# Six layers on one core: grouped square roots, three single banks for each score pass, and an output bias multiplied in on TensorE

## The diff under test

Five things are edited. The first pass gets three banks instead of two, and the second three single banks instead of two double ones. A unit of the second pass is one bank instead of two, so that a quad has 16 exponentials instead of 8 in the rotary layer and 11 instead of 6 in the causal one, and `probs` has eight halves instead of four buffers. The square roots of up to four items are one ScalarE operation: the items 0 to 3, 4 to 7, 8 to 11, 12 to 14, and 15 alone. The output bias is no longer added by GpSimd; behind each of the four output products of an item TensorE adds a product of a row of ones with the bias row. In the query-softmax layer the residual addition moves from the end of a step into the next one, behind the normalisation there, which makes five stages of four.

```diff
+ROOTS = 4
+def root_group(n, items):
+    first = n - n % ROOTS
+    last = min(first + ROOTS, items) - 1
+    if last == items - 1:
+        return (n, n) if n == last else (first, last - 1)
+    return first, last
...
-        second = [(kt, pair, 512, 512) for kt in range(4) for pair in ((0, 1), (2, 3))]
+        second = [(kt, (j,), 512, 512) for kt in range(4) for j in range(4)]
...
-    second = [(kt, pair, (4 - kt) * 128, 512) for kt in (0, 1) for pair in ((0, 1), (2, 3))]
-    second += [(2, (0, 1, 2, 3), 256, 256), (3, (0, 1, 2, 3), 128, 128)]
+    second = [(kt, (j,), (4 - kt) * 128, 512) for kt in (0, 1) for j in range(4)]
+    second += [(2, (0, 1), 256, 256), (2, (2, 3), 256, 256), (3, (0, 1, 2, 3), 128, 128)]
...
-            s_at = [0.04, 0.20, 0.36, 0.50, 0.66, 0.82]
+            s_at = [0.03, 0.11, 0.19, 0.27, 0.35, 0.43, 0.50, 0.57, 0.66, 0.74, 0.83]
...
-            s_at = [(i + 0.20) / 8 for i in range(8)]
+            s_at = [(i + 0.20) / 16 for i in range(16)]
...
-        at(t0 + (0.82 if n else 3.30), "turn", n, 0, 4)
...
-        at(r + 2.25, "mroot", n)
-        at(r + 2.65, "madd", n)
+        lo, hi = root_group(n, 2 * seqs)
+        if n == hi:
+            at(r + 2.25, "mroot", n)
+            for i in range(hi - lo + 1):
+                at(r + 2.65 + 0.4 * i, "madd", lo + i)
...
-    probs = [sb(f"probs{i}", [P, 1024]) for i in range(4)]
+    probs = [sb(f"probs{i}", [P, 512]) for i in range(8)]
...
-    FIRST, SECOND, SUMS, MISC = 0, 2, 6, 7
+    FIRST, SECOND, SUMS, MISC = 0, 3, 6, 7
...
-            if i == 4:
-                if b == 0:
-                    g.wait_ge(misc_free, uses_of_misc("bias", n))
-                g.tensor_tensor(xs, xs, over(bias[layer(n)][:], 1, 4), ALU.add).then_inc(bias_added, 1)
...
-            act.wait_ge(m_total_ready, n + 1)
-            act.activation(m_total, m_total, ACT.Sqrt).then_inc(m_length_ready, 1)
+            lo, hi = root_group(n, items)
+            act.wait_ge(m_total_ready, hi + 1)
+            some = spare[:, 16 + 4 * (lo % ROOTS):20 + 4 * (hi % ROOTS)]
+            act.activation(some, some, ACT.Sqrt).then_inc(m_length_ready, hi - lo + 1)
...
-            if U >= 2:
-                pe.wait_ge(max_free, U - 1)
+            if U >= 3:
+                pe.wait_ge(max_free, U - 2)
...
-            if u >= 2:
-                pe.wait_ge(scores_free, u - 1)
+            if u >= 3:
+                pe.wait_ge(scores_free, u - 2)
...
-                last = pe.matmul(misc4[:, t, :], oT[:, t, :], weight(n, "wo")[:], start=True, stop=True)
+                pe.matmul(misc4[:, t, :], oT[:, t, :], weight(n, "wo")[:], start=True, stop=False)
+                last = pe.matmul(misc4[:, t, :], core["keep_kq"][0:1, :], bias[layer(n)][0:1, :],
+                                 start=False, stop=True)
...
-    MEASURE, PROJECT, SCORE, SUM = range(4)
+    MEASURE, PROJECT, SCORE, SUM, ADD = range(5)
...
                 apply(v, n, xn[p], tiles(X, n, per), p).then_inc(xn_ready, 1)
+            if on(ADD):
+                n, p = s - ADD, (par - ADD) % 2
+                xs = tiles(X, n, per)
+                v.wait_ge(out_ready, n + 1)
+                v.tensor_tensor(flat(xs), flat(xs), ps[:, OUT + p, :], ALU.add).then_inc(out_free, 1)
...
-            if on(SUM):
-                n, p = s - SUM, (par - SUM) % 2
-                xs = tiles(X, n, per)
-                v.wait_ge(out_ready, n + 1)
-                v.tensor_tensor(flat(xs), flat(xs), ps[:, OUT + p, :], ALU.add).then_inc(out_free, 1)
-        run_steps(v, items, 4, step, before=1)
+        run_steps(v, items, 5, step, before=1)
```

More of the change, by code:

```diff
@@ L234, in attention_stream @@
     spare = core["X1"]
-    m_xn, m_total = spare[:, 0:4], spare[:, 4:8]
-    m_xT = spare[:, 8:12].rearrange("p a c -> p (a c)")
-    m_squares = [spare[:, 12 + 4 * i:16 + 4 * i].rearrange("p a c -> p (a c)").rearrange("p (t c) -> p t c", t=2)
+    m_xn = spare[:, 0:4]
+    m_xT = spare[:, 4:8].rearrange("p a c -> p (a c)")
+    m_squares = [spare[:, 8 + 4 * i:12 + 4 * i].rearrange("p a c -> p (a c)").rearrange("p (t c) -> p t c", t=2)
                  for i in range(2)]
-    angle, turns = [spare[:, 20 + 2 * i:22 + 2 * i].rearrange("p a c -> p (a c)") for i in range(2)]
+    m_total = [spare[:, 16 + 4 * i:20 + 4 * i] for i in range(ROOTS)]
+    angle, turns = [spare[:, 28 + 2 * i:30 + 2 * i].rearrange("p a c -> p (a c)") for i in range(2)]
     m_stats = sb("m_stats", [P, 4, 6])
@@ L255, in attention_stream @@
     stats_ready, vare_ready, rstd_ready = sem("stats_ready"), sem("vare_ready"), sem("rstd_ready")
-    xn_ready, turned_ready, bias_added = sem("xn_ready"), sem("turned_ready"), sem("bias_added")
+    xn_ready, turned_ready = sem("xn_ready"), sem("turned_ready")
     misc_full, misc_free = sem("misc_full"), sem("misc_free")
@@ L346, in turn @@
         def turn(n, q, gq, i):
-            b = n % seqs
             rope = layers[layer(n)]["rope"]
-            xs = X[:, 4 * b:4 * b + 4, :]
             if i == 0:
@@ L377, in clear_future @@
             u = seconds(gq) + i
-            diagonal = probs[u % 4][:].rearrange("p (h c) -> p h c", c=stride)[:, 0:len(heads), 0:P]
+            diagonal = probs[u % 8][:].rearrange("p (h c) -> p h c", c=stride)[:, 0:len(heads), 0:P]
             g.wait_ge(scores_free, u + 1)
@@ L389, in m_sum @@
             g.wait_ge(misc_free, uses_of_misc("mpart", n, 0, 1))
+            if n == ROOTS - 1:
+                g.wait_ge(waves_ready, 1)
             for half in range(2):
-                last = g.tensor_tensor(m_total[:, 2 * half:2 * half + 2], m_squares[half][:, :, 0:P],
+                last = g.tensor_tensor(m_total[n % ROOTS][:, 2 * half:2 * half + 2], m_squares[half][:, :, 0:P],
                                        m_squares[half][:, :, P:2 * P], ALU.add)
@@ L397, in m_add @@
             xs = X[:, 4 * b:4 * b + 4, :]
-            g.wait_ge(m_length_ready, n + 1)
-            g.tensor_tensor(xs, xs, m_total, ALU.add).then_inc(m_added, 1)
+            g.wait_ge(m_length_ready, root_group(n, items)[1] + 1)
+            g.tensor_tensor(xs, xs, m_total[n % ROOTS], ALU.add).then_inc(m_added, 1)
         walk({"spread": root, "turn": turn, "split": split_part, "clear": clear_stacks, "scores": clear_future,
@@ L493, in exponentials @@
             u = seconds(gq) + i
-            b = u % 2
-            src = ps[:, SECOND + 2 * b:SECOND + 2 * b + 2, :].rearrange("p a c -> p (a c)")
+            src = ps[:, SECOND + u % 3, :]
             v = lambda t: t.rearrange("p (h c) -> p h c", c=stride)[:, 0:len(heads), 0:width]
             act.wait_ge(scores_ready, u + 1)
-            if u >= 4:
-                act.wait_ge(sums_ready, freed_by(u - 4))
-            act.activation(v(probs[u % 4][:]), v(src), ACT.Exp, scale=layers[layer(n)]["scale"])\
+            if u >= 8:
+                act.wait_ge(sums_ready, freed_by(u - 8))
+            act.activation(v(probs[u % 8][:]), v(src), ACT.Exp, scale=layers[layer(n)]["scale"])\
                 .then_inc(scores_free, 1)
@@ L584, in first_scores @@
                 pe.wait_ge(stack_loaded[q // 2], 16 * STACK_DMAS * (n + 1))
-            if U >= 2:
-                pe.wait_ge(max_free, U - 1)
+            if U >= 3:
+                pe.wait_ge(max_free, U - 2)
             for o, j in enumerate(heads):
                 h = 4 * q + j
-                last = pe.matmul(ps[:, FIRST + U % 2, o * stride:o * stride + width],
+                last = pe.matmul(ps[:, FIRST + U % 3, o * stride:o * stride + width],
                                  QS[n % 2][0:SHIFT_AT, h, qt * P:(qt + 1) * P], KS[n % 2][0:SHIFT_AT, h, 0:width],
@@ L607, in scores @@
                     pe.wait_ge(signs_loaded, 16 * 2)
-            if u >= 2:
-                pe.wait_ge(scores_free, u - 1)
+            if u >= 3:
+                pe.wait_ge(scores_free, u - 2)
             for o, j in enumerate(heads):
                 h = 4 * q + j
-                bank, c = SECOND + 2 * (u % 2) + o * stride // 512, o * stride % 512
-                last = pe.matmul(ps[:, bank, c:c + width], KS[n % 2][:, h, kt * P:(kt + 1) * P],
+                c = o * stride
+                last = pe.matmul(ps[:, SECOND + u % 3, c:c + width], KS[n % 2][:, h, kt * P:(kt + 1) * P],
                                  QS[n % 2][:, h, 512 - width:512], start=True, stop=True)
@@ L630, in sum_keys @@
                     last = pe.matmul(ps[32 * j:32 * j + DH + 1, SUMS, 512 - width:512], V[n % 2][:, kt, 4 * q + j, :],
-                                     probs[(seconds(gq) + u) % 4][:, o * stride:o * stride + width],
+                                     probs[(seconds(gq) + u) % 8][:, o * stride:o * stride + width],
                                      start=kt == 0, stop=kt == 3, tile_position=(0, 32 * j))
@@ L743, in maxima @@
             U = firsts(gq) + u
-            src = ps[:, FIRST + U % 2, :].rearrange("p (h c) -> p h c", c=stride)[:, 0:len(heads), 0:width]
```

(8 more changed lines are left out.)

## The computation

```python
x = x + _L0_attn_a_ref(_layernorm(x), ...)   # 16 heads of 8, causal softmax attention
x = x + _L0_ffn_ref(_layernorm(x), ...)      # sqrt((h @ cos A)**2 + (h @ sin B)**2)
x = x + _L0_attn_b_ref(_layernorm(x), ...)   # 16 heads of 8, rotary input, full softmax attention
x = x + _L0_ffn_ref(_layernorm(x), ...)
x = x + _L1_attn_a_ref(...)                  # linear attention and a gelu MLP
x = x + _L1_ffn_ref(_layernorm(x), ...)      # fp4-rounded gated MLP
x = x + _L1_attn_b_ref(_layernorm(x), ...)   # one head of 128, softmax over the queries
x = x + _L1_ffn_ref(_layernorm(x), ...)

# both 16-head layers, b = 8, s = 512; the causal one masks the scores first
scores = einsum('bhqd,bhkd->bhqk', q, k) * scale
attended = einsum('bhqk,bhkd->bhqd', softmax(scores, -1), v)
return attended.transpose(0, 2, 1, 3).reshape(b, s, d) @ Wo.T + bo
```

## The kernel as it stood

| what | before |
|---|---|
| median of 3 runs | 2023.92 us (2019.5 to 2027.14) |
| the profiled execution | 2022.12 us, its span 2020.4 us |
| mean granted TensorE clock | 0.948 |
| busy over the span: TensorE, VectorE, ScalarE, GpSimd | 1686.0, 1410.2, 1056.4, 520.4 us |
| busy in 250 to 480 us (causal layer, 230 us) | 193.03, 176.93, 140.42, 126.65 us |
| busy in 650 to 750 us (rotary layer, 100 us) | 91.62, 78.78, 64.81, 22.37 us |

### Profiler output for the unedited kernel

One profiled execution on the slowest core, in us unless ns is written; L12 is line 12 of the kernel. 1 busy time (PEld: TensorE's weight loads), 2 busy tenths in 40 slices (PEclk: granted clock), 3 DMA queues, 4 the chain that ended last, 5 costly groups with the idle time before them and its releaser, 6 DMA issues. The chain is left out here.

```text
span 2020.4 us, 36743 instructions
## 1 busy us (share of the span) xinstructions
PE 1686.0 (83%) x12704; PEld 941.8 (47%) x12781; DVE 1410.2 (70%) x4005; ACT 1056.4 (52%) x1727; POOL 520.4 (26%) x579
## 2 busy tenths in 40 slices
PE   3788888888988989888699999999997866688566
PEld 1233333333333333232366767767675645445454
DVE  6677777788777877775266667766674588655787
ACT  1466666656666666666354544445442355333453
POOL 5455555553333223300100000000002422200222
PEclk9799999999999999999699999999998988789798
DMA  5434332222221122200000000000000000000000
GB/s 95 58 62 96 61 65 49 49 47 46 48 48 24 25 48 48 40 9 1 0 1 2 2 2 2 2 3 1 2 2 1 1 0 0 1 0 0 6 16 21
DMA packets 56691, 49.82 MB, mean 25 GB/s; under 512 B 9221, under 2 KB 54469, under 8 KB 56517
## 3 DMA queue, kind: packets, MB, share of 16 engines
q1 hardware_dynamic: 53692, 46.45, 12.2%
q10 hardware_dynamic: 2824, 1.11, 0.4%
HBM read 7.10 MB, written 2.10 MB: 5 GB/s over the span
## 5 line engine op out<-in xcount | busy, mean ns | idle before, releaser
L500 ACT ACTIVATE at_probs<-ps 128x1024 f32<-128x1024 f32 (+1 forms) x448 | 427.6, 962 | 279.7 <-PE ps L613 273.7
L757 DVE TENSOR_REDUCE at_M<-ps 128x1 f32<-128x512 f32 x512 | 336.7, 686 | 109.5 <-PE ps L589 108.7
L589 PE MATMUL ps<-at_KS,at_QS 96*128 96x512 bf16 (+3 forms) x1024 | 321.8, 352 | 53.5 <-DVE at_M L752 21.0
L752 DVE CUSTOM_DVE_ANT_0 at_masked<-ps,at_mask_row 128x384 bf16<-128x384 f32 (+3 forms) x512 | 228.9, 486 | 74.9 <-PE ps L589 72.8
L630 PE MATMUL ps<-at_probs,at_V 128*9 128x512 f32 (+3 forms) x2048 | 233.0, 527 | 27.1 <-ACT at_C L508 12.3
L613 PE MATMUL ps<-at_QS,at_KS 128*128 128x512 bf16 x947 | 242.9, 343 | 15.1 <-DMA at_QS<-at_nmT 7.5
L589 PEld LDWEIGHTS ps<-at_KS,at_QS 96*128 96x128 bf16 x1024 | 91.6, 98 | 334.6 <-DVE at_M L757 150.7
L380 POOL TENSOR_SCALAR_AFFINE_SELECT at_probs<-at_probs 128x256 f32<-128x256 f32 (+1 forms) x192 | 93.9, 492 | 179.8 <-ACT at_probs L500 178.9
L613 PEld LDWEIGHTS ps<-at_QS,at_KS 128*128 128x128 bf16 x1024 | 93.2, 99 | 83.1 <-issue 25.2
L839 POOL TENSOR_TENSOR la_rstd<-la_vare,mhalf 128x4 f32<-128x4 f32 x16 | 16.1, 1008 | 414.7 <-DVE la_vare L834 414.7
L1250 DVE SCALAR_TENSOR_TENSOR la_phiq<-ps,la_ezq 128x512 f32<-128x512 f32 x64 | 44.2, 690 | 111.8 <-ACT la_ezq L1101 111.8
(11 more groups left out here) (258 smaller groups left out, 3373.7 us busy)
## 6 DMA issues: line engine op xcount, KB each, us to landing
at_QS<-at_splitq SPq DMA_DIRECT2D x288, 64.0 KB
at_KS<-at_splitk SPq DMA_DIRECT2D x279, 64.0 KB
out<-X SPq DMA_DIRECT2D x8, 256.0 KB, 2.3
at_QS<-at_nmT ACTq DMA_DIRECT2D x64, 8.0 KB
at_KS<-at_splitk ACTq DMA_DIRECT2D x9, 64.0 KB
w_raw<-fp_weights SPq DMA_DIRECT2D x1, 560.0 KB, 5.7
w_wv<-L_attn_a_wv SPq DMA_DIRECT2D x1, 512.0 KB, 6.8
w_wo<-L_attn_a_wo SPq DMA_DIRECT2D x1, 512.0 KB, 6.6
```

The source lines that it names most:

```text
L500: act.activation(v(probs[u % 4][:]), v(src), ACT.Exp, scale=layers[layer(n)]["scale"])\
L589: last = pe.matmul(ps[:, FIRST + U % 2, o * stride:o * stride + width], QS[n % 2][0:SHIFT_AT, h, qt * P:(qt + 1) * P], KS[n % 2][0:SHIFT_A ...
L752: last = v.tensor_tensor_reduce(masked[U % 4][:, o * stride:o * stride + width], src[:, o, :], mask_row[:, 512 - width:512], 1.0, 4 * NEG, ...
L757: v.tensor_reduce(M[gq % 2][:, heads[0]:heads[-1] + 1, qt], src, AX.X, ALU.max).then_inc(max_free, 1)
```

## Forecast, written ahead of the run

The prediction took TensorE to set the pace in the stream, busy 91.62 of 100 us from 650 us on. Its terms, 55 + 11 + 8 - 5 - 17 = 52 us, gave 1972 us, range 1935 to 2012 us.

## Measured

Faster: a run takes 1.1% less time than it did.

The changed kernel took 1999.15 us (median of four runs, 1997.26 to 2006.87) against 2022.47 us before; the ratio is 0.989, with a 95% interval of 0.9857 to 0.9923. It is faster, clear of the noise though by less than 2%: 23 us where the forecast had about 52.

The account below looks back on a forecast made before the run.

Parts of the forecast that it names:

- roots in groups: Square roots on ScalarE: grouping drops 11 of 16 switches, counted at 1 us each at TensorE, 11 us gained.
- addition behind the normalisation: Query-softmax layer: moving the addition behind the normalisation TensorE needs next gives about 1 us in each of eight steps, 8 us.
- single-bank units in the second pass: Exponentials of one bank: about 70 us more ScalarE work, most of which fits its waiting; charged 5 us.
- third bank for the first pass: First pass waiting for VectorE to empty a bank: 40 us off the rotary half, 15 us off the causal, together 55.
- bias on TensorE: Bias rows double the output product, 1.05 us per item on the pacing engine: 16 items, 17 us lost.
- the way to a slower time that the prediction had named: Single-bank exponentials leave ScalarE no slack, three small banks fill, TensorE stops there: 2040 us; slower had chance 0.10.

## Looking back

### Why the prediction was right or wrong

The direction was right and the gain was half of the forecast, 23 us in place of 52. The main cause is one term: the output bias as one-row products on TensorE, put at 17 us (twice the output product, 1.05 us per item), costs 44 us. The widest step after it, the third bank, brought 37 of its 55 us. With the bias put back on GpSimd alone the kernel took 1954.37 us (ratio 0.9672), against 1999.15 us (0.989) with it on TensorE.

Along one path from the old kernel to the new one, with each ratio to the kernel before and 1% as 20.2 us (another order would share it out otherwise, since the parts act on each other; by the intervals of the ratios, a step is known to within some 5 to 8 us):

| step added | forecast | measured | from |
|---|---|---|---|
| roots in groups | -11 us | -32 us | groups alone, 0.984 |
| addition behind the normalisation | -8 us | -11 us | length of that layer, 107.6 to 96.3 us |
| single-bank units in the second pass | +5 us | +15 us | roots, addition and units, with two banks for the first pass, 0.9857 |
| third bank for the first pass | -55 us | -37 us | the same with the third bank, 0.9672 |
| bias on TensorE | +17 us | +44 us | the whole change, 0.989 |
| sum | -52 us | -22 us | |

The four steps of the stream can be read a second way, as the time from the first to the last of the 16 output additions, in one trace each: -32, +14, -39 and +44 us. That the sum came within 30 us of the forecast is in part luck: three steps came out 55 us worse than forecast, and two 24 us better.

**The bias.** The step that failed is "the bias rows double the output product". It took the duration of a product in a run of like ones. In the changed kernel products over 128 rows and over one row alternate, and each starts 0.41 us behind the last, 3.23 us for eight, against 0.89 us for the four with the bias on GpSimd: 16 times 2.34 us are 37 of the 44 us. One item adds a stop of TensorE for a DMA, 4.1 us with the products alternating and 0.9 us with the bias on GpSimd; why that DMA comes later is not shown. The same eight sums with the bias product widened to 128 rows start 0.22 us apart, 1.79 us, and the kernel took 1970.30 us (0.9763); with the four one-row products behind the four others, 2.07 us and 1976.14 us (0.9789). So eight changes of the row count cost 1.44 us, 0.18 us each, and two cost 0.28 us. Widened, the term is what was forecast: 0.9763 against 0.9672 without it is 18 us. That alternating is what costs is shown by these two runs; why it costs is not. The Trainium skill, "TensorEngine Tiling (Array Packing)", section Key Properties, says that changing the tiling mode, not just the tile, drains TensorE. The 0.18 us per change would fit that; that a one-row product counts as another mode is read into it here, and no run shows it. The score passes, which alternate 96 and 128 rows 0.22 us apart, show that not every change of rows costs.

The delay also reaches VectorE, whose order is fixed: its additions of the product waited 39.7 us over the 16 items, 6.8 us before. Since the longer products and the DMA stop already make up about 41 us, these waits look like the same delay seen from VectorE; they were not tried apart.

**The roots.** The prediction said "ScalarE has slack, so I count 1 us each at TensorE", and here it erred to the low side. ScalarE's average slack says nothing of a stop of 3.2 us in one piece (two loads of 1.283 us and an operation of 0.63 us) in a fixed order. With the groups alone the kernel took 1984.51 us (0.984): an item without a root, from one output addition on VectorE to the next, takes 4.2 us less in the causal half and 3.7 us less in the rotary half. In the new banks the price is 5.6 and 3.8 us (50.9 to 45.3 us and 61.6 to 57.8 us). With a copy in place of each root, which needs no loads, a rotary item takes 57.8 us, as one without a root does, and a causal one 47.1 to 48.7 us. So the loads are all of the price in the rotary half, and 2.2 to 3.8 of the 5.6 us in the causal half. The half clock that follows each stop looked like the multiplier and was not in the causal half: with TensorE kept busy through the stops the clock stayed at 1.00 there, an item took 0.9 us less (50.9 to 50.0 us), and the kernel with the new banks and units alone took 2005.38 us against 2007.45 us. The Trainium skill, "ScalarE: Activation LUTs", section Rules for kernel authors, says to group functions by table set. The runs agree: 32 us for eleven roots whose loads are gone. The same section of the Trainium skill budgets about 2.7 us for every switch to another set, by which the two switches of a lone root would take 5.4 us (an estimate from that figure). The trace shows less on ScalarE, two loads of 2.57 us together with the root right between them; the kernel paid 3.7 to 5.6 us for it.

Little is left to gain from the groups: a group still holds ScalarE for 4.5 us (two loads and 1.91 us for 2048 columns), and TensorE for 5.05 us in the causal half. Even with no loads at all the kernel, with a copy in place of each root, is only about 10 us faster than with the groups (1945.32 against 1954.37 us, both with the bias on GpSimd), and moving the groups half a quad later changed nothing (1955.33 us).

**The third bank.** The mechanism, a first pass that waits for VectorE to empty one of two banks, was right: with the bias on GpSimd the kernel took 1992.93 us with the first pass on two of its three banks, and 1954.37 us on three. The size was too high, 55 against 37 us. The weight load's waits fell by 37 us per 300 us of the rotary half (103.3 to 66.3 us); the items became 6% shorter (61.5 to 57.8 us), which is 18 us per 300, so half of what was removed had been real. The forecast took 25 us per 300 as real and removable. So most of the error lies in the rotary half, where 40 us were forecast and eight items shortened by 3.7 us are 30 us; in the causal half it was 15 us against eight times 1.4 us (46.7 to 45.3 us), which is 11 us.

**The single-bank units** were charged 5 us for 70 us more ScalarE work. By the path above they cost 15 us: with two banks in the first pass, an item rises from 45.5 to 46.7 us and from 60.8 to 61.5 us. The added busy time of ScalarE's exponentials was only 30 us (430.0 to 460.3 us in the changed kernel), so the charge was not too low because ScalarE had more to do than forecast. In 300 us of the rotary half, from the run with the groups alone to the one with two banks in the first pass, the weight load's waits for exponentials, ahead of the product with the values, rose from 14.8 to 23.3 us, and those of the second pass for a bank came to 5.9 us, with none listed without the change. That TensorE would stop at the second pass was the way to a slower time that the prediction had named; it was too small to turn the sign. The second pass also has three banks in place of four in this step, which was not separated from the smaller units.

**The query-softmax layer** measured 11 us for 8 us. The addition was rightly seen to stand ahead of the normalisation, but a step became 1.2 to 3.0 us shorter (12.5 to 14.3 us before, 11.3 us after), more than the 1.06 us of the addition and its wait, and a stage was added. From 1780 to 1850 us the granted clock also rose from 0.89 to 1.00. What share each has was not separated.

### What to carry to other kernels

Cost a product by a run of products like those that it will stand among: a one-row product between full ones paid for two changes of the row count, and the widened one was cheaper. A stop in an engine with a fixed order is priced by its length in one piece and by who waits behind it, not by that engine's average slack, so measure a stop by the distance between like events (items here) with and without it, not by the one wait that the profile lists. And when a change has five parts that share a path, undo them one by one: here one part, the bias, gave back twice what the whole change kept.

### What was not expected of the hardware

A change between 128-row and one-row products cost 0.14 to 0.18 us at a granted clock of 1.00 (2.4 GHz), nearly as much as a product of 128 float32 columns takes (0.22 us). The passes of the scores alternate 96 and 128 rows and start 0.22 us apart, without a visible cost. After a stop of TensorE of 3.78 us at a root the granted clock showed 0.5 (1.2 GHz), and a key projection took 2.07 us in place of 1.12 us; holding the clock up took only 0.9 us off an item. In the query-softmax layer the clock from 1780 to 1850 us was 0.89 before, 0.93 in the changed kernel with that layer as before, and 1.00 in the changed kernel.
